# First stacks of a feature-interaction kernel issued from ScalarE's queue, mlp weight pieces from SyncE without a wait between them

### Which function is being tuned?

```python
idx = x + OFFSETS[None, :]
e = emb[idx]                                   # B x 24 x 32
z = e.mean(axis=2)
A = relu(relu(z @ se_w1.T) @ se_w2.T)
v = e * A[:, :, None]
def _bilinear(t, bl_W, bl_b):                  # 276 pairs (i, j), i < j
    vi = t[:, I_IDX, :]
    vj = t[:, J_IDX, :]
    p = (jnp.einsum('bpe,pef->bpf', vi, bl_W) + bl_b) * vj
    return p.reshape(t.shape[0], -1)
concat_p = jnp.concatenate([_bilinear(e, bl_W, bl_b), _bilinear(v, bl_W, bl_b)], axis=1)
h = _bn_relu(concat_p @ w1 + b1, g1, be1)      # 64 wide, statistics over the batch
h = _bn_relu(h @ w2 + b2, g2, be2)             # 32 wide
return sigmoid((h @ w3 + b3).squeeze(1))
```

### What does the change do?

The sixteen transfers that build the first chunk's first four stacks are issued by ScalarE, after the high part of block 0 and ahead of the wait for the vectors. SyncE issues mlp pieces 2 and 3 right behind the vectors (their only wait, for the table rows whose memory they overwrite, stays), then goes on with the swap of block 0. In the other chunks SyncE issues the stacks as before. The bytes moved are the same.

```diff
@@ SyncE
-            build_stack(users[0], 0)
+            load_mlp_late(2)
+            load_mlp_late(3)
             for n in range(NCH):
-                for i in users[1:4]:
-                    build_stack(i, n)
-                    if n == 0 and users.index(i) < 3:
-                        load_mlp_late(users.index(i) + 1)
+                if n:
+                    for i in users[1:4]:
+                        build_stack(i, n)
                 swap(0, n)
@@ ScalarE
+            def first_stacks():
+
+                for i in users[0:4]:
+                    for q in (0, 2, 1, 3):
+                        if q == 1:
+                            act.wait_ge(lo_ready, 1)
+                        nc.scalar.dma_start(stack[q * E:(q + 1) * E, field_at(i, 0)[1], :, :].bitcast(F32),
+                                            HL[i % 4 * E:(i % 4 + 1) * E, 0, :, q % 2, :].bitcast(F32)
+                                            ).then_inc(stack_in[field_at(i, 0)[1]], 16)
@@
             hidden(0)
             high(0, 0)
+            act.wait_ge(hi_ready, 1)
+            first_stacks()
             act.wait_ge(vectors_in, 16 * 4)
```

### What did one profiled run look like?

How to read it: one execution, slowest core, us unless ns; L and a number is a source line. 1 busy time by engine, 2 the same in 40 slices (tenths; PEclk the granted TensorE clock), 3 DMA queues, 4 the chain that set the end, 5 groups by cost and what they waited for, 6 DMA issues and landing times.

```text
span 553.4 us, 7015 instructions
## 1 busy us (share of the span) xinstructions
PE 510.4 (92%) x2523; PEld 220.3 (40%) x2523; DVE 440.4 (80%) x413; ACT 85.6 (15%) x110; POOL 285.0 (51%) x297
## 2 busy tenths in 40 slices
PE   7989408999998989999999999999999999999997
PEld 4334104444443434444434334444434344444443
DVE  3889517778969968778889787878899888899864
ACT  4675201010020002010030012010120200000005
POOL 5787775777777777777777777773000000000000
PEclk9999758999998999999999999999999999999999
DMA  6479999736544786354554875354557852655720
GB/s 150 145 166 205 201 229 245 178 61 165 136 100 110 175 210 143 94 140 96 136 137 121 200 164 130 96 131 130 123 115 163 189 134 60 141 123 134 174 64 1
DMA packets 49296, 77.71 MB, mean 140 GB/s; under 512 B 14514, under 2 KB 22122, under 8 KB 48110
## 3 DMA queue, kind: packets, MB, share of 16 engines
q1 hardware_dynamic: 40046, 72.53, 55.0%
q0 software_dynamic: 9216, 4.74, 5.2%
HBM read 14.30 MB, written 0.01 MB: 26 GB/s over the span
## 4 chain that ended last, share of the span: by engine, by line
PE 75%; issue 3%; DVE 3%; SPq 3%; DMA 2%; ACT 1%; DVEq 0%; ACTq 0%
PE sums L556 43%; PE Y L542 28%; SPq L419 3%; DVE Q L892 2%; DMA stack<-HL 2%; PE Y L508 2%; PE sums L520 1%; PE Y L529 1%; PE Y L667 0%; ACT L804 0%; DVE EV L867 0%; SPq L428 0%; ACT HL L811 0%; ACT HL L800 0%; ACT HL L806 0%
## 5 line engine op out<-in xcount | busy, mean ns | idle before, releaser
L892 DVE SCALAR_TENSOR_TENSOR Q<-Y,pair_bias,EV 128x1024 f32<-128x1024 f32 x264 | 324.6, 1277 | 74.2 <-PE Y L542 39.2
L492 POOL DMA_INDIRECT nat<-in_emb,xs x288 | 282.9, 982 | 91.3 <-issue 87.2
L556 PE MATMUL sums<-Q,mlpW 128*64 128x512 f32 x1104 | 259.9, 603 | 0.0
L542 PE MATMUL Y<-stack,pairW 128*128 128x512 f32 x624 | 177.5, 417 | 25.1 <-issue 18.2
L542 PEld LDWEIGHTS Y<-stack,pairW 128*128 128x128 f32 x624 | 109.0, 190 | 124.7 <-issue 79.0
L556 PEld LDWEIGHTS sums<-Q,mlpW 128*64 128x64 f32 x1104 | 70.6, 137 | 140.5 <-issue 128.1
L744 ACT CAST HL<-EV 128x1024 fp32r<-128x1024 f32 x24 | 25.0, 1047 | 174.0 <-DMA stack<-HL 148.3
L842 DVE TENSOR_SCALAR HL<-Q,H 125x2048 bf16<-125x2048 f16 x48 | 34.1, 764 | 8.2 <-ACT Q L686 4.4
L618 PE MATMUL Y<-HL,mlpW 125*32 125x512 bf16 x576 | 33.9, 380 | 1.1 <-DVE HL L842 1.1
L717 ACT COPY EV<-Y 128x1024 f32<-128x1024 f32 x9 | 9.1, 1013 | 141.1 <-PE Y L508 113.4
L873 DVE TENSOR_TENSOR HL<-EV,HL 128x1024 fp32r<-128x1024 f32 x24 | 29.2, 1215 | 1.1 <-ACT HL L744 1.1
(11 more groups left out here) (63 smaller groups left out, 97.1 us busy)
## 6 DMA issues: line engine op xcount, KB each, us to landing
stack<-HL SPq DMA_DIRECT2D x368, 128.0 KB
mix<-EV SPq DMA_DIRECT2D x24, 256.0 KB
nat<-in_emb,xs POOLq DMA_INDIRECT x288
mlpW<-in_mlp_weights SPq DMA_DIRECT2D x3, 1088.0 KB, 20.2
EV<-EV SPq DMA_DIRECT2D x24, 128.0 KB, 2.6
mlpW<-in_emb SPq DMA_DIRECT2D x6, 500.0 KB
pairW<-Q SPq DMA_DIRECT2D x8, 320.0 KB, 9.7
pairW<-EV SPq DMA_DIRECT2D x8, 320.0 KB, 15.0
```

The source lines that it names most:

```text
L492: nc.gpsimd.indirect_dma_start(nat[:, nat_slot(J, n), t, r * E:(r + 1) * E], None, emb, bass.IndirectOffsetOnAxis(ap=xs[:, n * TB + t, f:f ...
L542: mm = nc.tensor.matmul(Y[slot][:, s, :], pairW[:, tile * PARTS:(tile + 1) * PARTS], stack[:, field_at(i, n)[1], s, :], start=(k == 0), st ...
L556: mm = nc.tensor.matmul(acc(n)[s * M1:(s + 1) * M1, :], mlpW[:, g, s, :], Q[:, where, s, :], start=(g == 0), stop=(g == NG - 1))
L892: nc.vector.scalar_tensor_tensor(out=Q[:, at % Q_SLOTS, :, :], in0=Y[slot][:], scalar=pair_bias[:, g:g + 1], in1=second, op0=ALU.add, op1= ...
```

### How fast was the old version?

| | |
|---|---|
| time, median of 3 runs | 552.34 us (549.13 to 552.4) |
| profiled execution, time | 555.25 us |
| profiled execution, span | 553.4 us |
| mean granted TensorE clock | 0.971 |
| PE busy | 510.4 us (92%) |
| DVE busy | 440.4 us (80%) |
| ACT busy | 85.6 us (15%) |
| POOL busy | 285.0 us (51%) |

### What was expected?

The prediction took transfers to bound the kernel where the change acts: first stack 8 us earlier, about 2.5 us left after the delayed vectors, 552.3 - 2.5, about 550 us. It forecast 549.8 us, range 544.5 to 553.5 us.

### What happened to the run time?

The edit cost 0.99% of the run time.

The change made the kernel slower: 556.63 us against 553.56 us for the kernel before, medians of 20 runs each. The ratio is 1.0099, with a 95% interval of 1.0078 to 1.0121 (it leaves disturbed runs out, so it isn't that of the medians, which is 1.0055). So the loss is 3.1 us by the medians and some 5.5 us by the ratio; in the profiled pair it is 3.4 us of the span.

A forecast was written before the change was run, and what follows sets the result against it.

The forecast's parts named there:

- What bounds the stage: Start of the products: bound by transfers, TensorE idle for 18.24 us while the DMA engines are full at about 235 GB/s.
- The backlog: Ahead of field 0's stack in the queue: some 14 us of pair weights and mlp pieces, about 3.3 MB at 235 GB/s.
- The first stack 8 us earlier: Start of the products: stack 0 (0.52 MB at 75 GB/s), issued by 70 us, lands at about 77, 8 us earlier.
- The share of the queue: First stacks: the engines serve both queues in turn, with about a third for ScalarE's queue, 75 GB/s.
- The vectors as the brake: Block 1's low part, before group 6: vectors slowed to 90 us hold ScalarE, leaving about 2.5 of the 8 us.
- The sum of the prediction: Whole kernel: 552.3 - 2.5, about 550 us; up to 8 us gained, 544 us, were the vectors delayed less.
- The way to slower: Field 2's stack: ScalarE's queue gets a fifth, landing about 92 us, clock longer at half, 556 us; slower by over 1%: 0.1.

### Why was the prediction wrong?

- **What bounds the stage.** The prediction said that transfers bound it: TensorE idles until the first stack lands, 17.5 us after it was issued, with the DMA engines full. That held.
- **The backlog.** It was taken as 3.3 MB spread over all engines. The trace of the kernel before had it otherwise: of the 64 parts of field 0's stack 44 had landed by 78.5 us and the last 20, five of every sixteen, came at 82.1 to 84.8, and the wait is for the last. Every table load of 125 rows has five landing signals (and one more as SyncE finishes issuing it), that is, runs on five engines, which so carry 3 MB that the others don't. With each table load split into 112 and 13 rows the kernel before took 543.22 us and the products began 6.1 us after the high part of block 0 (the start of ScalarE's cast, the last work ahead of the stacks) instead of 18.7. Half of that is the lag of the five; the other half is best explained by SyncE, which had been held up by the table loads and now issued the biases 13.4 us and the first pair weights 3.5 us sooner; the two halves were not tried apart. The Trainium skill, "DMA: Bandwidth & Descriptors", section "Why a DMA increments its semaphore by 16 and not by 1", says that a hardware-issued transfer uses the largest number of engines up to 16 that divides the slowest dimension of both its access patterns; for 125 that is five, and the trace agrees (five landing signals per table load, and 29 for 112 and 13 rows together).
- **The first stack 8 us earlier (the step that failed).** It was to land at 77 us and landed at 84.7; before it was 84.8. Counted from block 0's high part, the products started 0.9 us sooner (17.74 us instead of 18.65), not 8. The share of the queue was sized well for the engines together: between 76 and 82 us ScalarE's queue moved 68 to 84 GB/s of some 250 to 295, 23 to 34%, near the 75 assumed. But its first packet came at 73.3 us, 5.2 us after the issue, where the forecast let it start by 70. And what was left on the engines that lagged came no sooner by the second queue than it had by waiting in the first. With the change in place but mlp pieces 2 and 3 held back, the products still began 18.3 us after the high part, against 18.7 before: ScalarE's queue alone was worth nothing measurable (553.54 against 553.70 us). The same page, section "Issuing engines are not separate DMA queues", says that transfers issued by several engines interleave on the same 16 DMA engines and that only issue time is saved; this run agrees.
- **The vectors as the brake.** They were forecast at 90 us, holding block 1's low part back, which took 5.5 of the 8 us out of the sum. They came at 84.5, and the wait did not matter: with the change in place but pieces 2 and 3 held back they came at 86.1 and no time was lost. Block 1's low part starts at 94.38 us, ten microseconds behind them, when VectorE comes to it in its order.
- **The main cause of the loss.** SyncE now sends mlp pieces 2 and 3, 2.29 MB first needed at groups 34 and 51, ahead of the swap and beside the stack of field 2, which group 5 needs. With the change kept and only the two pieces held back the time was 553.54 us against 553.70 before (ratio 1.0021, 0.9988 to 1.0054): the loss was gone. With only the pieces moved and all transfers left to SyncE it was 561.11 us. With the table loads split, the kernel with the change took 550.29 us, and 545.01 when the pieces were held back too: 5.3 us. The sum of the prediction had no term for this.
- **The way of the loss, by one trace of each kernel.** In the kernel before, field 2's stack stood ahead of both pieces and landed at 86.5 us; now it landed at 90.6. TensorE, free at 89.87, could multiply group 5 only at 90.65, which used up most of the 0.9 us that the start had gained. Then its granted clock fell from 2.4 to 1.2 GHz for 3.4 us, so that twelve contractions took 4.49 us instead of 2.79. That makes 1.5 us by group 3's contraction, counted from block 0's high part, all of it the clock's. The clock fell behind short stops of TensorE and did not fall in the trace with the pieces held back; that the stops brought it down is read from this order, not tried by itself.
- **The way to slower** that the prediction named, with a chance of 0.1, is what happened: field 2's stack too late at a forecast 92 us (90.6 measured), the clock longer at half, 556 us (556.63 measured). It was thought to need a share of a fifth for ScalarE's queue; it happened with a quarter to a third, since the first packet was late and the last of sixteen parts decides. That its time fits to 0.6 us is in part luck: the late stack itself cost nothing net against the kernel before, and of the 2.6 us that the traces show 1.1 arise elsewhere.
- **Open.** Another 1.1 us of the 2.6 in the profiled pair arise between groups 45 and 48 of chunk 0, where ScalarE waits for a stack's landing (9.39 us instead of 8.27) before it serves the next chunk's gates. In the other runs this spot moved by -0.9 to +1.3 us. It goes with the pieces: these three groups took 9.1 to 9.7 us in the three kernels that send pieces 2 and 3 early, 8.3 and 8.9 in the two that send them between the stacks, 7.8 and 7.4 in the two that hold them back. How the pieces would reach so far was not settled, and each is one trace.

### What carries over to other kernels?

Here a second issuing queue didn't pass the backlog; it shared the same DMA engines with it, and it was only worth what its share gave on the engine that was last. Keep bytes that are needed late out of the queues until the bytes that are needed now have landed: sending the two late mlp pieces early saved nobody anything and cost the first stacks their place. Before the order is tuned, look at whether the parts of one transfer land together: here loads of 125 rows ran on five engines, and splitting off 13 rows gave 1.7%.

### What did the runs show of the hardware?

- One transfer's sixteen parts landed 9 us apart (mlp piece 0, 67.5 to 76.5 us in the kernel before), left over from table loads issued between 1.3 and 28 us. With those split it was 2.1 us.
- SyncE itself was held up by these loads: the last four took it 19.4 us to issue (8.9 to 28.3 us), and with each split in two the same four took 9.5 us.
- The first packet of ScalarE's queue came 5.2 us after its issue in the kernel after, 4.3 us with the pieces held back and 4.0 us with the tables split, but 1.3 us with both, where SyncE's queue had just run nearly empty (10 GB/s between 68 and 70 us). So in these four traces a new queue was not served at once while the engines were busy; what makes it wait was not tried.
- Transfers of large rows ran faster than those of small ones: the stretch in which the engines moved mlp pieces (packets of 8.7 KB and more) reached 377 GB/s with the pieces ahead of all stacks, while stacks almost alone (packets of 2 KB, from on-chip memory to on-chip memory) ran at 207 to 210 GB/s between 76 and 80 us with the tables split and the pieces held back, and at 225 to 237 between 78 and 82 us with the tables split alone under the change. Size and place of the rows differ together here, so which of them counts is not shown.
- In the kernel after, TensorE's granted clock fell to half for 3.4 us behind stops of 0.20 and 1.19 us that ended at 88.72 and 90.65 us, and not in the kernel before behind stops of 0.17 and 0.46 us at the same place.
